# Out-degrees counted in the list build instead of the first edge pass, and a sort step that reads its turned keys half from PSUM

## The edit

The compares of sources and their products leave the first edge pass, with `lo_s`, `hi_s` and the setup that made them. In the build PE multiplies each of a chunk's 16 `hot_lo` tiles by a constant weight (`marks`, one column of ones in a 128x256 array, cut so that the column lands at row k of the result), so that 128 steps are summed into one 128x128 tile in a fifth bank; ACT copies that tile once every eight chunks. 34 small products after the build give the out-degrees. In the sort, the exchange that followed each turn is done while the keys come back from PSUM: ACT copies one half of them to SBUF, and DVE takes `min` and `max` of the other half in PSUM and that copy. Four more units of gathers go ahead of the step keys and four more beside the build; the last eight bodies of the pass have none.

```diff
-KEPT_SORT, KEPT_KEYS = 30, 4
-KEPT_BUILD = LBODIES
+KEPT_SORT, KEPT_KEYS = 34, 4
+KEPT_BUILD = LBODIES + 4
...
+        step_hi = small(LCOLS // 2).bitcast(BF16)
+        step_hot = eattr[:, :, :].rearrange("p s c -> p (s c)")[:, 0:LCOLS * NB // 2].bitcast(BF16).rearrange("p (c h) -> p c h", c=LCOLS)
+        step_deg = qparts[1][:, 0:LS]
...
+        def turned_keys(turn, side, bit, b, m):
+
+            return (by_bits(ps[:, 4 * (turn % 2) + b // 4, 0:m * P], 1 << bit, 2),
+                    by_bits(key_bufs[1 - side][:, b * P:(b + m) * P], 1 << bit, 2))
...
-            with sp.Fori(0, LBODIES // 2, 1) as i:
+            with sp.Fori(0, KEPT_BUILD // 2, 1) as i:
...
-            with sp.Fori(0, ITERS // 2, 1) as k:
+            rest = KEPT - KEPT_AHEAD
+            with sp.Fori(0, rest // 2, 1) as k:
                 for half in range(2):
                     keep_unit(sp.snap(k + KEPT_AHEAD // 2), half)
                     load_body(sp.snap(k * 2 + (1 + half)))
+            for i in range(rest + 1, ITERS):
+                load_body(i)
...
             g.tensor_copy(ident_bf[:, :], ident[:, :]).then_inc(s_const, 1)
+            g.memset(marks[:, P - 1:P], 1.0).then_inc(s_const, 1)
...
-            def build_chunk(r, i):
-                n1 = pe.snap(i * RING + (r + 1))
+            def build_chunk(c, i):
+                r = c % RING
+                n1 = pe.snap(i * (2 * RING) + (c + 1))
                 pe.wait_ge(hot, n1)
                 for j in range(BANKS_A):
+                    if j == BANKS_A - 1:
+                        if c == 0:
+                            pe.wait_ge(deg_free, i)
+                        for t in range(CH):
+                            k = c * CH + t
+                            m = mm(ps[:, BANKS_A, 0:P], marks[:, P - 1 - k:2 * P - 1 - k], hot_lo[:, r % 2, t // 2, :, t % 2],
+                                   start=(k == 0), stop=(k == P - 1))
+                        if c == 2 * RING - 1:
+                            m.then_inc(deg_full, 1)
                     pe.wait_ge(bank_free[j], n1)
...
-            mm(ps[:, 3, 0:NB], zero_bf[:, :], zero_bf[:, 0:NB], start=True, stop=False, skip_group_check=True)
-
-            def count_sources(q, i):
-                pe.wait_ge(histo[q], i + 1)
-                for t in range(GROUP):
-                    mm(ps[:, 3, 0:NB], src_lo[:, q % 2, t // 2, :, t % 2], src_hi[:, q % 2, t // 2, :, t % 2], start=False, stop=False,
-                       skip_group_check=True)
+            pe.wait_ge(deg_free, LBODIES // 2)
+            for c in range(LCOLS):
+                m = mm(ps[:, 3, 0:NB], step_deg[:, c * P:(c + 1) * P], step_hot[:, c, :], start=(c == 0), stop=(c == LCOLS - 1))
+            m.then_inc(s_setup_pe, 1)
...
-                count_sources(q, i)
...
+            def copy_degrees(i):
+
+                act.wait_ge(deg_full, i + 1)
+                nc.scalar.activation(step_deg[:, i * P:(i + 1) * P] if isinstance(i, int) else step_deg[:, bass.ds(i * P, P)],
+                                     ps[:, BANKS_A, 0:P], ACT.Copy).then_inc(deg_free, 1)
...
+            banks = 0
+            for turn, (side, n, bit) in enumerate(SORT_TURNS):
+                for b in range(0, n, 4):
+                    banks += 1
+                    old, new = turned_keys(turn, side, bit, b, min(4, n - b))
+                    act.wait_ge(sort_turned, banks)
+                    nc.scalar.activation(new[:, :, 1, :], old[:, :, 1, :], ACT.Copy).then_inc(sort_halved, 1)
...
-            chain(v.tensor_scalar(int_lo, steps_src, P - 1, None, ALU.bitwise_and))
-            ready("step_lo")
-            chain(v.tensor_scalar(int_hi, steps_src, P.bit_length() - 1, None, ALU.logical_shift_right))
-            ready("step_hi")
...
-            chain(v.tensor_scalar(f_pen, f_dst, float(P - 1), BIG, ALU.subtract, ALU.mult))
-            await_act("step_hi")
-            chain(v.tensor_tensor(f_hi, f_hi, f_pen, ALU.max))
-            chain(v.scalar_tensor_tensor(out=f_hi, in0=f_dst, scalar=-BIG, in1=f_hi, op0=ALU.mult, op1=ALU.max))
...
-                        dve.wait_ge(sort_turned, banks)
-                        chain(v.tensor_copy(key_bufs[1 - side][:, b * P:(b + m) * P], ps[:, 4 * (turn % 2) + b // 4, 0:m * P]))
+                        old, new = turned_keys(turn, side, bit, b, m)
+                        dve.wait_ge(sort_halved, banks)
+                        v.tensor_tensor(new[:, :, 0, :], old[:, :, 0, :], new[:, :, 1, :], ALU.min).then_inc(chain_dve, 1)
+                        v.tensor_tensor(new[:, :, 1, :], old[:, :, 0, :], new[:, :, 1, :], ALU.max).then_inc(chain_dve, 1)
+                        links[0] += 2
+                    dve.wait_ge(chain_dve, links[0])
...
                     if k > 7:
-                        across(n)
-                        for bit in range(min(k, 14) - 8, -1, -1):
+                        across(min(k, 14) - 8, n)
+                        for bit in range(min(k, 14) - 9, -1, -1):
                             exchange(bit, n)
-                        across(n)
-                    for bit in range(min(k, 7) - 1, -1, -1):
+                        across(6, n)
+                    for bit in range(min(k, 7) - 1 - (k > 7), -1, -1):
                         exchange(bit, n)
...
+                chain(v.tensor_copy(step_hi[:, PAIR_COLS:], missing))
+                chain(v.tensor_tensor(step_hot, bc(step_hi, NB), mid(iota[:, 0:NB], LCOLS), ALU.is_equal))
...
-                    compare(src_lo[:, q % 2, :, :, :], lo_s, now + q * GROUP)
                     if old:
                         add(p, 3, pi, w, width)
-                    compare(src_hi[:, q % 2, :, :, :], hi_s, now + q * GROUP, NB).then_inc(histo[q], 1)
                     messages(q, i, H0, C0, 0, gath0)
```

More of the change, by code:

```diff
@@ L23 @@
 NSC = -(-STEPS // P)
-TURNS = [(k, c, min(c + 4, NSC)) for k in range(4) for c in range(0, NSC, 4)]
+TURNS = [(k, c, min(c + 4, NSC)) for k in range(2) for c in range(0, NSC, 4)]
 PITCH = 104
@@ L109, in sort_turns @@
         if k > 7:
[L110 to L113, removed]
+            turns.append((side, sort_blocks(k), min(k, 14) - 8))
+            side ^= min(k, 14) - 7 & 1
+            turns.append((side, sort_blocks(k), 6))
         side ^= min(k, 7) & 1
@@ L119 @@
 LTURNS = [(k, c, min(c + 8, LCOLS)) for k in range(2) for c in range(0, LCOLS, 8)]
-assert KEYS_AFTER % 2 == 0 and LBODIES % 2 == 0 and ITERS % 2 == 1 and 2 * ITERS == KEPT == KEPT_AHEAD + ITERS - 1
+assert KEYS_AFTER % 2 == 0 and LBODIES % 2 == 0 and ITERS % 2 == 1 and 2 * ITERS == KEPT and KEPT_BUILD % 2 == 0 and LCOLS * 2 == LBODIES
 assert LISTS[-1][0] * P * P <= EDGES and MORE_LISTS % 2 == 0 and MORE_LISTS < W_LISTS and LIST_GROUPS < W_ROW and PAIRS < 4095
@@ L171, in gnn_stack @@
         src_s = sb("src_s", [P, STEPS + BODY], I32)
-        drel_s, lo_s, hi_s = (sb(n, [P, STEPS + BODY], BF16) for n in ("drel_s", "lo_s", "hi_s"))
+        drel_s = sb("drel_s", [P, STEPS + BODY], BF16)
         rows = sb("rows", [2, STEPS + BODY], I32)
@@ L180, in gnn_stack @@
         ones = sb("ones", [P, P])
-        zero_bf = sb("zero_bf", [P, P], BF16)
+        marks = sb("marks", [P, 2 * P], BF16)
+        zero_bf = marks[:, P:]
         eps = sb("eps", [P, 1])
@@ L206, in gnn_stack @@
         eattr = sb("eattr", [P, BODY, D])
[L208 to L215, removed]
         prod = tab[:, 0:GROUP * D].rearrange("p (j c) -> p j c", j=GROUP)
@@ L256, in gnn_stack @@
         msgs = sems("msgs", GROUPS)
-        histo = sems("histo", GROUPS)
+        deg_full = sem("deg_full")
+        deg_free = sem("deg_free")
         eloaded = sems("eloaded", GROUPS)
@@ L261, in gnn_stack @@
         sort_turned = sem("sort_turned")
+        sort_halved = sem("sort_halved")
         s_reach = sem("s_reach")
@@ L307, in gnn_stack @@
             "p (c e) -> p c e", c=NSC).bitcast(I32) for i in range(2))
-        int_lo = acc[:, 0:NSC * P].rearrange("p (c e) -> p c e", c=NSC).bitcast(I32)
-        int_hi = acc[:, NSC * P:2 * NSC * P].rearrange("p (c e) -> p c e", c=NSC).bitcast(I32)
         f_src, f_dst = (part[:, 0:2 * NSC * P].bitcast(F32).rearrange("p (c e) -> p c e", c=NSC) for part in qparts[0:2])
-        f_lo = tmp[:, :, :].rearrange("p a b -> p (a b)")[:, 0:NSC * P].rearrange("p (c e) -> p c e", c=NSC)
-        f_hi = tmp[:, :, :].rearrange("p a b -> p (a b)")[:, NSC * P:2 * NSC * P].rearrange("p (c e) -> p c e", c=NSC)
-        f_pen = acc[:, 2 * NSC * P:3 * NSC * P].rearrange("p (c e) -> p c e", c=NSC)
         mx_col = sb("mx_col", [P, 2], I32)
@@ L353, in gnn_stack @@
         paircol_i, hi_off, w_off = (small(MCOLS).bitcast(I32) for _ in range(3))
+        step_hi = small(LCOLS // 2).bitcast(BF16)
+        step_hot = eattr[:, :, :].rearrange("p s c -> p (s c)")[:, 0:LCOLS * NB // 2].bitcast(BF16).rearrange("p (c h) -> p c h", c=LCOLS)
+        step_deg = qparts[1][:, 0:LS]
+        past_n = tab[:, LS + 2 * P:LS + 2 * P + PAIR_COLS * NV].rearrange("p (c v) -> p c v", c=PAIR_COLS)
```

(86 more changed lines are left out.)

## The computation

```python
x = _layernorm(x + L0(x))      # attention over edges: softmax by dst, 4 heads
x = _layernorm(x + L1(x))      # graph convolution with degrees
x = _layernorm(x + L2(x))      # edge-attribute attention, 8 heads
x = _layernorm(x + L3(x))      # two symmetric-normalised convolutions

# L1
out_deg = segment_sum(ones, src, N)
in_deg = segment_sum(ones, dst, N)
ci, cj = clip(out_deg, 1) ** -0.5, clip(in_deg, 1) ** -0.5
agg = segment_sum(feat[src] * ci[src, None], dst, N) * cj[:, None]
h = where(in_deg[:, None] > 0, agg, feat)
return h @ weight + bias
```

## The kernel as it stood

| | |
|---|---|
| median of 3 runs | 6513.01 us (6504.66 to 6513.97) |
| the profiled execution | 6512.48 us, span 6510.7 us |
| busy | PE 5028.3 us, DVE 4745.5, POOL 3305.1, ACT 2282.9 |
| sort | about 116 to 523 us; a turned block set (13 blocks) is copied in about 2.4 us, an exchange of 13 blocks (four operations of 416 elements) takes 2.3 |
| POOL in the sort | idle 50.29 us until 530.15, for the store of a unit (SyncE waited for the sorted keys) |
| step-key gathers | from 571.7 us |
| build | 641 to 1327 us, a chunk in 2.50 us; 700 to 1240 us: DVE busy 94%, PE 65%, ACT 85%, granted clock 0.67 to 0.70 |
| first edge pass | about 1338 to 2512 us; 1400 to 2500 us: DVE busy 1031.44 us, PE 1023.49, POOL 760.18, ACT 623.81, granted clock 0.55 |
| list pass, 2700 to 3100 us | PE busy 400.00 us, granted clock 1.00 |

### One profiled run, no edit

How to read it: one execution, slowest core, us unless ns; L and a number is a source line. 1 busy time by engine, 2 the same in 40 slices (tenths; PEclk the granted TensorE clock), 3 DMA queues, 4 the chain that set the end, 5 groups by cost and what they waited for, 6 DMA issues and landing times.

```text
span 6510.7 us, 154980 instructions
## 1 busy us (share of the span) xinstructions
PE 5028.3 (77%) x41308; PEld 4321.7 (66%) x41309; DVE 4745.5 (73%) x14127; ACT 2282.9 (35%) x4082; POOL 3305.1 (51%) x3313
## 2 busy tenths in 40 slices
PE   2111666679999994999788888888888859998997
PEld 1111555578888883777677777777777747776775
DVE  7896999989999999666566666666666666665665
ACT  1000888855555553000344444444444430001000
POOL 5775777776777771000177777777777720000000
PEclk7555666655555555999799999999999969998998
DMA  4222888855555552788344444444444428885886
GB/s 86 67 63 42 290 290 290 290 168 141 141 142 142 142 141 65 245 268 264 111 118 118 117 118 118 117 118 117 118 118 117 117 59 267 268 261 175 268 268 203
DMA packets 758654, 1069.19 MB, mean 164 GB/s; under 512 B 346604, under 2 KB 488588, under 8 KB 758478
## 3 DMA queue, kind: packets, MB, share of 16 engines
q1 hardware_dynamic: 588210, 679.98, 34.8%
q0 software_dynamic: 131200, 245.76, 16.6%
q10 hardware_dynamic: 39168, 142.62, 5.4%
HBM read 831.94 MB, written 235.96 MB: 164 GB/s over the span
## 4 chain that ended last, share of the span: by engine, by line
PE 29%; DVE 27%; POOL 24%; issue 15%; DVEq 3%; DMA 1%; ACT 1%; SPq 0%; ACTq 0%; POOLq 0%
POOL gath L634 24%; PE ps L835 14%; PE ps L853 10%; DVE qp L1354 5%; DVE acc L1101 4%; DVE onehot_f L1494 4%; DVE gath L1494 2%; DVEq L378 2%; PE ps L773 2%; PE ps L663 2%; DVE logit L1560 1%; DVE logit L1573 1%; DVE dvals L1555 1%; DVE msg L1535 1%; DVE onehot L1080 1%
## 5 line engine op out<-in xcount | busy, mean ns | idle before, releaser
L624 POOL DMA_INDIRECT kept_rows<-table,src_s x1616 | 1690.4, 1046 | 662.1 <-issue 487.5
L634 POOL DMA_INDIRECT gath<-table,src_s x1616 | 1545.2, 956 | 549.5 <-issue 492.0
L710 PE MATMUL ps<-msg,onehot_f 128*128 128x101 f32 (+1 forms) x6464 | 1300.7, 365 | 42.6 <-DVE msg L1535 16.8
L710 PEld LDWEIGHTS ps<-msg,onehot_f 128*128 128x128 f32 x6464 | 1157.2, 269 | 113.9 <-DVE msg L1535 96.4
L835 PE MATMUL ps<-qp,tab 128*128 128x288 bf16 x6120 | 843.7, 287 | 141.7 <-DVEq L1072 141.7
L1620 DVE TENSOR_REDUCE msg<-ps 128x96 f32<-128x288 f32 x1473 | 664.8, 451 | 306.9 <-issue 163.8
L944 ACT ACTIVATE onehot_f<-onehot 128x512 f32<-128x512 bf16 x808 | 887.5, 1099 | 0.0
L1101 DVE TENSOR_TENSOR acc<-acc,ps 128x101 f32 (+1 forms) x3232 | 824.8, 255 | 39.5
L1723 DVE TENSOR_TENSOR tab<-gath,ps 128x384 f32<-128x384 f32 x404 | 223.9, 554 | 786.1 <-DMA gath<-table,src_s 778.6
L835 PEld LDWEIGHTS ps<-qp,tab 128*128 128x128 bf16 x6120 | 600.1, 98 | 295.4 <-issue 142.5
L948 ACT ACTIVATE msg<-logit 128x16 f32<-128x16 f32 (+1 forms) x808 | 179.7, 222 | 1640.9 <-DVE logit L1737 1126.6
(11 more groups left out here) (267 smaller groups left out, 6789.4 us busy)
## 6 DMA issues: line engine op xcount, KB each, us to landing
tab<-alist SPq DMA_DIRECT2D x612, 320.0 KB
alist<-tmp ACTq DMA_DIRECT2D x272, 512.0 KB
tab<-alist SPq DMA_DIRECT2D x528, 256.0 KB
fetch<-kept_rows SPq DMA_DIRECT2D x202, 400.0 KB, 3.2
gath<-fetch SPq DMA_DIRECT2D x404, 200.0 KB
eattr<-in_edge_attr SPq DMA_DIRECT2D x1616, 48.0 KB
onehot_f<-alist SPq DMA_DIRECT2D x153, 288.0 KB, 3.2
onehot_f<-alist SPq DMA_DIRECT2D x132, 256.0 KB, 3.5
```

The lines of the kernel that those rows point to most:

```text
L624: pool.indirect_dma_start(kept_rows[:, n % 2, t, :], None, table[0], bass.IndirectOffsetOnAxis(ap=src_s[:, s:s + 1], axis=0)).then_inc(gat ...
L634: pool.indirect_dma_start(gath[:, q * GROUP + j, 0:2 * D], None, table[1], bass.IndirectOffsetOnAxis(ap=src_s[:, s:s + 1], axis=0)).then_i ...
L710: m = mm(ps[:, 6 + q % 2, t * PITCH:t * PITCH + width], onehot_f[:, q, t, :], source(t), start=True, stop=True)
```

## Timing with the edit

The kernel now needs 0.77% less time.

| | before | changed |
|---|---|---|
| median of 3 runs | 6513.01 us | 6465.39 us (6457.0 to 6466.68) |
| ratio to before | 1 | 0.9923, 95% interval 0.991 to 0.9936 |
| span of the profiled execution | 6510.7 us | 6463.6 us |
| VectorE (DVE) has the step-key indices | 571.7 us | about 531 us |
| step-key gathers begin | 571.7 us | 552.2 us |

The kernel is 0.77% faster, some 50 us. By the traces the first pass is 58.0 us shorter, it begins 14.8 us later, and all behind it takes 3.9 us less: together 47.1 us. In a second set of runs, on another chip, the changed kernel came to 0.9934 (0.9918 to 0.9951) of the kernel before.

The account below looks back on a forecast made before the run. GpSimd's 10.4 us a body was to bound the first edge pass for its first 92 bodies. 6,513 - 116 (pass) - 32 (sort and setup) + 8 (build) = 6,373 us, range 6,315 to 6,450.

Parts of the forecast that it names:

- what a body of the pass would take: First edge pass: DVE falls to about 8.4 us a body, GpSimd's 10.4 us becomes the bound, minus 116 us.
- the head of the kernel: Sort and setup: 28 us saved over 20 turns, 10 in setup; idle absorbs most added gathers; 32 us taken.
- The strongest way to a slower kernel: Build: clock stays at half, 272 chunks take 3.8 us each, 350 us more, 6,720 us; slower 0.09.
- the 8 us that I had added: Build: 8 us added for bank handovers and short half-clock stretches.

Follow-up runs that it names:

- joined: Changed kernel with compares and products both back in the first pass, the products reading the compared tiles and waiting for them: 6498.34 us, ratio 0.9996.
- apart: Changed kernel with compares and products both back in the first pass, the products reading the identity and waiting for no compare: 6494.79 us, ratio 0.9986.

## Looking back

### Why the prediction was wrong: right direction, 50 us in place of 140

**Main cause of the gain.** The counting of sources left the first edge pass, that pass went from 1,183.8 to 1,125.8 us, and this is the whole gain: with compares and products both put back the kernel took 0.9996 of the time before. The price was VectorE's, not TensorE's: with the products alone put back the pass took 1,127.6 us, with the compares alone 1,154.0. Both put back gave back 26 of the 58 us (1,151.8); by the traces most of the other 32 lies in the moment at which GpSimd's rows are stored, told below. The pass begins 14.8 us later than before, which takes a quarter of the 58 away.

**The step that failed: what a body of the pass would take.** I forecast that VectorE's work in a body of 11.58 us would fall to about 8.4 us (by my own terms, 94% of 11.58 less 2.7, it is 8.2), so that GpSimd's 10.4 us would set the body, and 116 us would be saved. Measured was a body of 11.0 us, in which VectorE was busy for 9.7 (176.5 of 200 us) and its chain was still last, while GpSimd waited for stores for 78.6 of 800 us. I had taken off the compares' durations, 0.67 us a group. From start to start they took 0.51, and of that the wait for ScalarE's exponential took back 0.20 and the later register load 0.13: a group fell from 2.76 to 2.58 us. The compares had been cheap, as they filled waits that are now empty. The Trainium skill, in "VectorE: DVE Perf Modes", section "The TRN2 errata — SBUF-src ops pay a fixed extra latency per instruction", says that small operations each pay a latency that is exposed between instructions. The trace agrees in part: a 128x16 operation still takes 0.08 us from start to start, but the rest of the 0.17 us that it is shown with is not exposed, since its neighbour begins within it.

**What I had not seen: a store and a register load meet once a body.** Four groups of 2.58 us are 10.3 us; the branch of the loop adds 0.35 to 0.40, and most of the rest of the 11.0 is one register load of VectorE that takes longer than its 0.34 us while a unit's 400 KB store is under way: in 52 of 73 bodies, 0.67 us on average and up to 1.0, together 0.23 us a body. With a 50 KB store in its place the longest was 0.36 us, a body took 10.74 us and the pass 1,102.2. The kernel before had the same collision in each of its bodies (a load up to 1.01 us, 0.33 us a body, body 11.59). It also explains most of why the compares and products put back gave back only 26 of the 58 us: with them the store goes out later in the body, VectorE's longest load in 800 us was 0.61 us, the loads cost 0.04 us a body, and the body took 11.23. The store is later because GpSimd is: its units take 11.3 us with the compares back, as long as the body, and after the new split it enters the pass without a lead, where before it waited for stores for 79 of 800 us. That the later store is what spared VectorE, and that split and compares together make it late, is read from the traces and not tested by itself; the old split with the compares in was not run outside the kernel before. With the collision almost gone on both sides, the counting is worth about 11.23 - 10.74 = 0.49 us a body, some 50 us by this estimate; with it, 58.

**The second step that failed: the head of the kernel.** I forecast 32 us less until the pass begins. It began 14.8 us later. VectorE did its part: the step-key indices were ready 41 us earlier (38 were forecast), and with the sort of before put back, the pass began 20.6 us later. But the change also put four more units of gathers ahead of the step keys and four more beside the build, and GpSimd, which had idled for 50 us at the end of the sort, had none left: it gathered without a wait from 80 to 1,345 us. I let that idle time absorb most of the units and gave the end of the queue no term. From 540 us, where my 32 us would put the step keys, 34 of these and 72 units at 1.25 us a gather end at about 1,303 us, level with the end of the build; that is an estimate from the trace. The end came 42 us later, at 1,345, while the build was over at about 1,310: the step keys began at 552 and not 540 us, and five gathers beside VectorE's table operations took 1.6 to 6.9 us each in place of 0.95, 16 us more in all; the other 14 us are spread. With the old split of units alone the pass began at 1,294.6 us, 38.6 earlier than before the change (32 were forecast), and the kernel took 0.9858 of the time before. The new split thus costs 0.65%, almost as much as the change as a whole gains.

**What was right.** The build stayed at 2.50 us a chunk. Its granted clock, 0.67 to 0.70 with 16 products a chunk, was 1.00 with 32, and 16 products took 1.08 us throughout. The strongest way to a slower kernel, a build at the low clock, did not come; the 8 us that I had added were not needed.

### What to carry to other kernels

Price an operation that is to leave an engine's chain from start to start, with the waits that it now covers behind it, and not by its duration: here 0.67 us of durations were worth 0.18. When work is shifted along a queue that feeds a later stage, add up that queue to its last entry and compare it with the moment when the stage could begin; one that has just lost its idle time has become the path. And put a change of placement (here the split of the units) to a test of its own, as it can take back what the rest gains.

### What the runs showed of the hardware

- A register load of VectorE from SBUF takes 0.34 us (median 345 ns of 291) and up to 1.03 us while a 400 KB store reads SBUF; with a 50 KB store at most 0.357. TensorE's own loads reached 949 ns where the store came later in the body. The Trainium skill, in "SBUF — State Buffer", section "Who interferes with whom", says that a DMA never contends with a compute engine. For register loads these runs show otherwise, and the measurement decides.
- The 200 KB loads into SBUF, four a body, did not lengthen them: with small stores they stayed, and so did the 0.357 us.
- More products raised the granted clock where nothing else was added, from 0.68 to 1.00 in the build and from 0.54 to 0.74 in the pass, where TensorE was busy for less time with more work. With the compares back beside the same products it was 0.58 (joined) and 0.61 (apart), so more products alone do not settle it.
- Operations of VectorE from PSUM with one SBUF operand (128x256, 424 and 415 ns) last as long as the one from SBUF alone (420 ns).
